# A token-routed transformer kernel: an inverse root moved from GpSimd to VectorE, a weight matrix loaded expert by expert, and three PSUM banks for the second gate

## The chip, the cores and the metric

The chip is a Trainium2. The program runs on one of its cores, whose engines (TensorE, VectorE, ScalarE, GpSimd and SyncE) each work through an instruction stream of their own in order and meet only at semaphores. The metric is the device time of one execution in microseconds, lower being better.

## What is computed

The reference is a small two-layer model over 32 sequences of 144 tokens (16 image patches and 128 text tokens, width 192, so 4608 tokens in all), in fp32:

```
h = concat(patches(x) @ W + b + pos, txt)
h = h + L0_attn(layernorm(h))      # linear attention, 12 heads of 64; q, k, v through small MLPs
h = h + L0_ffn(layernorm(h))       # rmsnorm, 16 experts, best 4 per token, swiglu
h = h + L1_attn(layernorm(h))      # quantised attention
h = h + L1_ffn(layernorm(h))       # 8 experts, best 2 per token, gelu, and a spectral term
...
def _mlp(x, W, b, g, be):
    return jax.nn.gelu(_ln(x @ W + b, g, be), approximate=False)
```

What matters here is the end of L0_attn and the start of each FFN. The attention output of each head of 64 goes through three such MLPs in a row, then through the projection Wo and is added to h. The new row is normalised, gate logits are computed, the best K experts are chosen, and the row is sent to the places of its experts. Each expert then multiplies its rows by two weight matrices.

## The kernel before

The kernel is one program of stages that follow each other, each a block with one stream per engine. The two stages called dispatch are the ones that the change touches: "d0" for layer 0 (with three MLPs, nm = 3, in front) and "d1" for layer 1 (none, nm = 0). Both walk over 36 tiles of 128 tokens in steps j, and in every step each engine does its share for several tiles at different depths.

In d0, step j holds: for MLP n = 0, 1, 2 the tile j - 2n. For one tile and one MLP, TensorE multiplies (`dense`, L899 and L901, into the PSUM tile y with two buffers), ScalarE squares in two halves (L983), VectorE sums the squares per head (L1037, 128x12 results), GpSimd raises the sums to the power -1/2 (`rsqrt`, L1205), VectorE multiplies y by that (L1041, tile z), TensorE transposes z (L912), and ScalarE applies gelu into the tile `big` (L990). VectorE's `normalise` holds the sum and the multiplication back to back, so that it stands still between them until GpSimd's result is there. After the three MLPs TensorE projects (`project`, L923), VectorE adds and takes moments (L1049 to L1053), GpSimd makes the inverse deviation of four tiles at once (`rstd`, L1210), VectorE normalises (L1072 to L1078), TensorE transposes the row (`turn_rows`, L933), ScalarE copies it (`copy_rows`, L997), TensorE makes the logits (`gate`, L941), VectorE adds their bias (`logits`, L1082) and, once per four tiles, chooses experts (`choose`, L1094 to L1107). TensorE then counts the choices (`count`, L950) and VectorE turns the counts into places (`places`, L1113 to L1122). ScalarE repeats the row K times (`repeat`, L1003) and GpSimd sends it with K indirect DMAs (`send`, L1219 and L1224). Rows to be sent have two buffers: `repeat` and `send` of tile i wait until the DMAs of tile i - 2 have landed.

The order within a step is written out by hand for every engine. On VectorE it is normalise(0), logits, normalise(1), places, normalise(2), add, deviations, norm, choose. On GpSimd it is rsqrt(0), the first half of the sends, rsqrt(1), the second half, rsqrt(2), rstd. On TensorE it is dense(0), gate, turn(2), dense(1), turn(0), count, dense(2), turn(1), project, turn_rows.

The tile `big` holds the attention output, 768 columns for each token tile, and later the first expert matrix w1 of layer 0, which takes 1536 columns for each of 16 experts. SyncE's stream of d0 (`loads`) issues the constants, the reload of h, 51 fills of the send area, and then waits until 32 tiles are projected before it issues w1 (L2027) and its bias row (L2028). The stage `experts` waits for w1, the bias row and w2 before it starts (`w_in`), and issues w2 itself.

In both dispatch stages one PSUM bank, gps, takes turned rows, logits and counts by turns. So `turn_rows` of a tile waits for the logits of the tile before, and `count` of a group waits for the logits of the first tile after the group.

Of the kernel before, what the change touches and what calls it, by code (L numbers as in the profile page):

```python
# [25 lines left out]
U32 = mybir.dt.uint32  # L26
# [3 lines left out]
P = 128  # L30
B, N, NIMG = 32, 144, 16
D = 192
DC = D // 2
# [766 lines left out]
TG = 4  # L800
# [4 lines left out]
def dispatch(m, tag, src, mlps, chunks, names, h, spare, rms, E, K, cols, G, slots, weight, comb, expert, at_row, sp_work):  # L805
# [16 lines left out]
    item = {q: of for of, q in dense_at.items()}  # L822
    xs = m.xs[0 if rms else 1]
    xs_zero = m.xs_zero[0 if rms else 1]
    with ExitStack() as c:
        sb = lambda name, shape, dt=F32: m.sb(c, tag + name, shape, dt)
        if nm:
            sq = sb("sq", [P, 2, NH, HD + 1])
            ss = sb("ss", [P, 4, NH])
            rs = sb("rs", [P, 4, NH])  # L830
            z = sb("z", [P, 4, HP, P])
# [30 lines left out]
        gps = m.psum(c, tag + "gps", [P, 512])  # L862
# [8 lines left out]
        with m.nc.Block() as block:  # L871
# [19 lines left out]
            def _(pe):  # L891
# [34 lines left out]
                def turn_rows(i):  # L926
                    pe.wait_ge(t_ok, i + 1)
                    if i >= 1:
                        pe.wait_ge(lg_ok, i)
                    if i > TG:  # L930
                        pe.wait_ge(rb_ok, (i - 1) // TG)
                    for k in range(2):
                        mm = pe.transpose(gps[0:DC, k * P:(k + 1) * P], tr[:, i % 8, k * DC:(k + 1) * DC], m.ident[:])  # L933
                    mm.then_inc(gt_mm, 1)

                def gate(i):
                    if i == 0:
                        pe.wait_ge(g_in, 48)
                    pe.wait_ge(tT_ok, i + 1)
                    for k in range(2):  # L940
                        mm = pe.matmul(gps[:, 256:256 + cols], tT[:, i % 2, k, :], gw[:, k, :], start=(k == 0), stop=(k == 1))  # L941
                    mm.then_inc(gd_mm, 1)

                def count(g):
                    pe.wait_ge(sel_ok, g + 1)
                    pe.wait_ge(lg_ok, min(TG * g + TG + 1, NT))
                    if g == 0:
                        pe.wait_ge(r_in, 8 * 16)
                    for k, by in enumerate((tri, ones)):
                        mm = pe.matmul(gps[:, k * 64:k * 64 + TG * E], by[:], sel[:].rearrange("p t e -> p (t e)"),  # L950
                                       start=True, stop=True)
                    mm.then_inc(pre_mm, 1)
# [23 lines left out]
            def _(act):  # L976
# [16 lines left out]
                def copy_rows(i):  # L993
                    act.wait_ge(gt_mm, i + 1)
                    if i >= 2:
                        act.wait_ge(gd_mm, i - 1)
                    act.activation(tT[:, i % 2], gps[0:DC, 0:2 * P].rearrange("p (c n) -> p c n", c=2), ACT.Copy).then_inc(tT_ok, 1)  # L997
# [26 lines left out]
            def _(dve):  # L1024
# [6 lines left out]

                def normalise(n, i):
                    q = dense_at[n, i]
                    dve.wait_ge(sq_ok, 2 * q + 2)
                    if q == 0:
                        dve.wait_ge(eps_ok, 1)
                    dve.tensor_reduce(ss[:, q % 4, :], sq[:, q % 2], AX, ALU.add).then_inc(ss_ok, 1)  # L1037
                    dve.wait_ge(rs_ok, q + 1)
                    if q >= 4:
                        dve.wait_ge(tp_ok, 2 * turn_at[item[q - 4]] + 2)  # L1040
                    dve.tensor_tensor(z[:, q % 4].rearrange("p (a b) (e d) -> p a (b e) d", a=2, d=HD),  # L1041
                                      y[:, q % 2, :, 0:384].rearrange("p a (h d) -> p a h d", d=HD),
                                      rs[:, q % 4, :].rearrange("p (a h) -> p a h", a=2).unsqueeze(3).to_broadcast([P, 2, 6, HD]),
                                      ALU.mult).then_inc(z_ok, 1)
# [35 lines left out]
                def logits(i):  # L1080
                    dve.wait_ge(gd_mm, i + 1)
                    dve.tensor_tensor(G[:, i, :], gps[:, 256:256 + cols], gb[:], ALU.add).then_inc(lg_ok, 1)  # L1082
# [26 lines left out]
                def places(g):  # L1109
                    t = slice(TG * g, TG * g + TG)  # L1110
                    dve.wait_ge(pre_mm, g + 1)
                    for k in range(TG):
                        link(dve.tensor_tensor(run[:, TG * g + k + 1, :], run[:, TG * g + k, :],  # L1113
                                               gps[:, 64 + k * E:64 + (k + 1) * E], ALU.add))
                    dve.tensor_tensor(pos[:], run[:, t, :], gps[:, 0:TG * E].rearrange("p (t e) -> p t e", e=E),
# [74 lines left out]
            def _(pool):  # L1190
# [36 lines left out]
                for j in range(steps + 1):  # L1227
# [4 lines left out]
                    for n in range(1, nm):  # L1232
                        if inside(j - 2 * n):
                            rsqrt(n, j - 2 * n)
# [18 lines left out]
def experts(m, tag, xs, E, C, gated, tiles, w1, w2, w_in, expert, at_row, w2_name=None, beside=None):  # L1253
# [7 lines left out]
    with ExitStack() as c:  # L1261
# [19 lines left out]
        with m.nc.Block() as block:  # L1281
# [42 lines left out]
            def _(pe):  # L1324
                pe.wait_ge(ones_ok, 1)
                pe.wait_ge(w_in, 48)
# [637 lines left out]
def model(nc, ins, out):  # L1964
    with ExitStack() as ctx:
# [22 lines left out]
        with ExitStack() as moe:  # L1988
# [33 lines left out]
            def loads(sp, p_mm):  # L2022
# [3 lines left out]
                sp.wait_ge(p_mm, E0 * 2 * 768 // (HP * P))  # L2026
                sp.dma_start(w1[0:DC], m.ins["w1_0"][0:DC]).then_inc(w_in, 16)  # L2027
# [6 lines left out]
            with ExitStack() as c:  # L2034
                w2 = m.sb(c, "w2_0", [P, E0, I0 // P, D])
                experts(m, "x0", m.xs[0], E0, I0 // P, True, SLOT0, w1, w2, w_in, expert, at_row, "w2_0")
            gather(m, "ga0", m.h, weight, comb, E0, K0, 0, stats)
        m.recycle()
        with ExitStack() as moe:
# [21 lines left out]
            experts(m, "x1", m.xs[1], E1, I1 // P, False, SLOT1, w1, w2, w_in, expert, at_row,  # L2061
# [115 lines left out]
```

## Time and profile before

| | us |
|---|---|
| three runs | 3103.84, 3107.21, 3108.68 |
| median | 3107.21 |
| profiled execution, its own time | 3104.51 |
| span of the profiled execution | 3102.7 |

The mean clock granted to TensorE in the span was 0.857 of full speed. By engine, TensorE's matmuls are busy for 2560.4 us (83%), VectorE for 1673.8 (54%), ScalarE for 1119.4 (36%) and GpSimd for 992.8 (32%). The stages lie about so: embedding, attention keys, state and queries from 0 to 646 us, d0 from 646 to 1390, the experts of layer 0 to 2090, their gather to 2167, the layer-1 attention to 2393, d1 to 2580, the experts of layer 1 to about 3050, and the last gather. A busy share over the whole span says little on any one of them. In each stage the question is which engine stands still, what ends its wait, and whether anything later in the stage is pushed by it.

### The profile page before, as it was taken

What the parts mean: (1) busy time and instruction counts of PE and PEld (TensorE: products, weight loads), DVE (VectorE), ACT (ScalarE), POOL (GpSimd) and SP (SyncE); (2) the same over time, 40 slices, a digit from 0 to 9 for tenths busy, and PEclk for the clock granted to TensorE, in tenths of its full rate; (3) what the DMA queues carried; (4) which work ended last, traced back from release to release, by engine and by line L of the source; (5) the groups of instructions that cost most, each with busy time, mean ns of one, the idle gap of its engine ahead of it and who ended that gap; (6) DMA issues with size and microseconds to landing.
All of it is one profiled execution on the core that took longest, in us unless ns stands there. A gap on an engine that the chain in (4) does not pass through costs nothing. (4 is left out here: it accounts for less than half of the span.)

```text
span 3102.7 us, 53844 instructions
## 1 busy us (share of the span) xinstructions
PE 2560.4 (83%) x14441; PEld 2027.2 (65%) x14442; DVE 1673.8 (54%) x4345; ACT 1119.4 (36%) x2283; POOL 992.8 (32%) x1145
## 2 busy tenths in 40 slices
PE   4997699958887887518999999985687676999996
PEld 2975599946766666406776777762676554777773
DVE  6785366624454455344555555549898654333335
ACT  2264233314444444213333333332575122333332
POOL 0044111135456666462222222220233562222220
PEclk6997799968888888658999999995898557999995
DMA  4973200069200000622111111116001411111104
GB/s 144 298 216 92 75 14 13 13 199 307 76 10 23 25 22 26 146 79 85 48 47 46 48 46 47 47 36 183 7 1 29 130 51 41 37 38 37 36 30 142
DMA packets 201609, 231.68 MB, mean 75 GB/s; under 512 B 18349, under 2 KB 186063, under 8 KB 200555
## 3 DMA queue, kind: packets, MB, share of 16 engines
q1 hardware_dynamic: 178956, 184.73, 21.2%
q0 software_dynamic: 21888, 44.97, 4.3%
q8 instruction: 69, 1.13, 0.2%
q10 hardware_dynamic: 640, 0.39, 0.1%
q14 instruction: 56, 0.46, 0.0%
HBM read 86.24 MB, written 143.36 MB: 74 GB/s over the span
## 5 line engine op out<-in xcount | busy, mean ns | idle before, releaser
L1346 PE MATMUL x0hps<-big,x0xT 96*128 (+1 forms) x1280 | 475.7, 494 | 0.0
L1317 POOL DMA_INDIRECT expert_out<-x0y,x0at x160 | 155.4, 972 | 492.8 <-ACT x0y L1413 254.4
L1205 POOL TENSOR_TENSOR d0rs<-d0ss,half 128x12 f32<-128x12 f32 x108 | 246.6, 2283 | 194.8 <-DVE d0ss L1037 193.9
L1346 PEld LDWEIGHTS x0hps<-big,x0xT 96*128 96x128 f32 (+1 forms) x1280 | 219.4, 191 | 93.5 <-issue 1.8
L1041 DVE TENSOR_TENSOR d0z<-d0y,d0rs 128x768 f32<-128x768 f32 x108 | 103.4, 957 | 318.4 <-POOL d0rs L1205 318.4
L901 PE MATMUL d0y<-mlp_w,big 128*128 128x128 f32 x1296 | 244.8, 336 | 0.0
L1346 PE MATMUL x1hps<-w,x1xT 97*128 (+1 forms) x640 | 235.6, 491 | 0.0
L901 PEld LDWEIGHTS d0y<-mlp_w,big 128*128 128x128 f32 x1296 | 197.0, 228 | 45.8 <-issue 45.8
L1420 DVE TENSOR_SCALAR region<-x0hps 128x384 f32<-128x384 f32 x160 | 89.2, 557 | 203.1 <-PE x0hps L1346 203.0
L983 ACT ACTIVATE d0sq<-d0y 128x384 f32<-128x384 f32 x216 | 106.1, 491 | 242.4 <-PE d0y L901 239.5
L1366 PEld LDWEIGHTS x0yps<-w,big 128*128 128x128 f32 x960 | 164.5, 189 | 44.1 <-issue 1.8
L1317 POOL DMA_INDIRECT expert_out<-x1y,x1at x80 | 77.6, 970 | 344.9 <-ACT x1y L1413 219.5
L1366 PE MATMUL x0yps<-w,big 128*128 x960 | 182.5, 326 | 1.3 <-ACT big L1393 1.3
L1366 PEld LDWEIGHTS x1yps<-w,x1aT 128*128 128x128 f32 x960 | 160.0, 190 | 23.0 <-issue 1.9
L1366 PE MATMUL x1yps<-w,x1aT 128*128 x960 | 169.3, 326 | 1.5 <-DVE x1aT L1436 1.5
L912 PE MATMUL d0tp<-ident,d0z 128*128 128x128 f32 x648 | 113.9, 324 | 65.7 <-DVE d0z L1041 65.0
L990 ACT ACTIVATE big<-d0tp,mlp_be,mlp_g 128x384 f32<-128x384 f32 x216 | 135.4, 668 | 80.7 <-PE d0tp L912 79.0
L1224 POOL DMA_INDIRECT slot_rows<-d0row,slots x144 | 145.3, 1009 | 43.5 <-issue 33.2
L1422 DVE TENSOR_TENSOR region<-region 128x384 f32<-128x384 f32 x160 | 89.3, 558 | 124.5 <-ACT region L1400 124.5
L1436 DVE COPY x1aT<-x1aps 128x384 f32<-128x384 f32 x80 | 44.6, 557 | 196.9 <-PE x1aps L1356 196.9
L1393 ACT ACTIVATE big<-x0aps 128x384 f32<-128x384 f32 x160 | 78.5, 491 | 190.0 <-PE x0aps L1356 190.0
L912 PEld LDWEIGHTS d0tp<-ident,d0z 128*128 128x128 f32 x648 | 94.5, 171 | 69.1 <-DVE d0z L1041 68.1
(400 smaller groups left out, 5385.2 us busy)
## 6 DMA issues: line engine op xcount, KB each, us to landing
slot_rows<-empty SPq DMA_DIRECT2D x111, 772.0 KB, 10.2
x0xin<-slot_rows SPq DMA_DIRECT2D x160, 96.5 KB, 1.9
w<-in_w SPq DMA_DIRECT2D x3, 4608.0 KB, 13.9
ga0g<-expert_out SPq DMA_DIRECT2D x36, 384.0 KB, 3.7
big<-in_w SPq DMA_DIRECT2D x1, 9216.0 KB, 48.8
x1xin<-slot_rows SPq DMA_DIRECT2D x80, 96.5 KB, 1.9
ga1g<-expert_out SPq DMA_DIRECT2D x36, 192.0 KB, 3.1
h<-h_in SPq DMA_DIRECT2D x1, 3456.0 KB, 9.6
```

Source lines behind the costliest of these rows:

```text
L901: mm = pe.matmul(y[:, q % 2, a, k * P:(k + 1) * P], src(i, 3 * a + k), m.mlp_w[:, mlps[n], :], start=False, stop=(k == 2))
L912: mm = pe.transpose(tp[:, a, k * P:(k + 1) * P], z[:, q % 4, 3 * a + k, :], m.ident[:])
L983: act.activation(sq[:, q % 2, 6 * a:6 * a + 6, 0:HD], y[:, q % 2, a, 0:384].rearrange("p (h d) -> p h d", d=HD), ACT.Square).then_inc(sq_o ...
L990: act.activation(src(i, slice(3 * a, 3 * a + 3)), tp[:, a, 0:384].rearrange("p (h n) -> p h n", n=P), ACT.Gelu, bias=m.mlp_be[:, at:at + 1 ...
L1041: dve.tensor_tensor(z[:, q % 4].rearrange("p (a b) (e d) -> p a (b e) d", a=2, d=HD), y[:, q % 2, :, 0:384].rearrange("p a (h d) -> p a h ...
L1205: pool.tensor_tensor(rs[:, q % 4, :], ss[:, q % 4, :], m.half[:], ALU.pow).then_inc(rs_ok, 1)
L1224: pool.indirect_dma_start(out=xs, out_offset=bass.IndirectOffsetOnAxis(ap=slots[:, i, k:k + 1], axis=0), in_=row[:, i % RS, k, :], in_offs ...
L1317: pool.indirect_dma_start(out=m.ys, out_offset=bass.IndirectOffsetOnAxis(ap=at[:, s:s + 1], axis=0), in_=y[:, s % 2, :], in_offset=None).t ...
L1346: mm = pe.matmul(hps[:, s, half, 0:HW], xT[0:r, s, k, :], w1[0:r, e, k, half * HW:(half + 1) * HW], start=(k == 0), stop=(k == 1))
L1366: mm = pe.matmul(yps[:, 0:D], aT[:, s, k, :], w2[:, e, k, :], start=(k == 0), stop=(k == C - 1))
L1420: dve.tensor_scalar(glu[:, s, :], hps[:, s, 0, 0:HW], 7.0, None, ALU.min).then_inc(glu_ok, 1)
L1422: dve.tensor_tensor(sig[:, s, :], glu[:, s, :], sig[:, s, :], ALU.mult).then_inc(prod_ok, 1)
```

## The change

Three parts.

First, the inverse root of the last of the three MLPs (n = 2) leaves GpSimd. VectorE computes it itself between the sum and the multiplication: a guess from the exponent by a shift and a subtraction on the bits, then three Newton steps of three instructions, eleven linked instructions on 128x12 in all. The other two MLPs keep GpSimd's power; `pow_at` counts these alone.

Second, w1 of layer 0 is loaded in sixteen transfers, one per expert, each issued when the two token tiles that lie in its columns are projected. The bias row follows the last of them. `experts` waits for the larger count.

Third, in d1 only, turned rows and logits go round three PSUM banks and the counts have a bank of their own. `turn_rows` waits for the logits of three tiles before, and `count` no longer waits for logits.

```diff
     item = {q: of for of, q in dense_at.items()}
+    pow_at, done = {}, 0
+    for q in range(len(item)):
+        pow_at[q] = done
+        done += item[q][0] < nm - 1
...
         pps = m.psum(c, tag + "pps", [P, 512])
-        gps = m.psum(c, tag + "gps", [P, 512])
+        banks = 1 if nm else 3
+        gps = m.psum(c, tag + "gps", [P, banks, 512])
+        cps = gps[:, 0, :] if nm else m.psum(c, tag + "cps", [P, 512])[:]
...
                 def turn_rows(i):
                     pe.wait_ge(t_ok, i + 1)
-                    if i >= 1:
-                        pe.wait_ge(lg_ok, i)
-                    if i > TG:
+                    if i >= banks:
+                        pe.wait_ge(lg_ok, i - banks + 1)
+                    if nm and i > TG:
                         pe.wait_ge(rb_ok, (i - 1) // TG)
                     for k in range(2):
-                        mm = pe.transpose(gps[0:DC, k * P:(k + 1) * P], tr[:, i % 8, k * DC:(k + 1) * DC], m.ident[:])
+                        mm = pe.transpose(gps[0:DC, i % banks, k * P:(k + 1) * P], tr[:, i % 8, k * DC:(k + 1) * DC], m.ident[:])
                     mm.then_inc(gt_mm, 1)
 
...
                 def count(g):
                     pe.wait_ge(sel_ok, g + 1)
-                    pe.wait_ge(lg_ok, min(TG * g + TG + 1, NT))
+                    if nm:
+                        pe.wait_ge(lg_ok, min(TG * g + TG + 1, NT))
+                    elif g >= 1:
+                        pe.wait_ge(rb_ok, g)
                     if g == 0:
                         pe.wait_ge(r_in, 8 * 16)
                     for k, by in enumerate((tri, ones)):
-                        mm = pe.matmul(gps[:, k * 64:k * 64 + TG * E], by[:], sel[:].rearrange("p t e -> p (t e)"),
+                        mm = pe.matmul(cps[:, k * 64:k * 64 + TG * E], by[:], sel[:].rearrange("p t e -> p (t e)"),
                                        start=True, stop=True)
                     mm.then_inc(pre_mm, 1)
...
+                def inverse_root(y, x):
+
+                    link(dve.tensor_scalar(guess[:], x.bitcast(U32), 1, None, ALU.logical_shift_right))
+                    link(dve.tensor_scalar(y.bitcast(U32), guess[:], -1.0, float(0x5f3759df), ALU.mult, ALU.add))
+                    for _ in range(3):
+                        link(dve.tensor_tensor(root[:], y, y, ALU.mult))
+                        link(dve.scalar_tensor_tensor(out=root[:], in0=root[:], scalar=-0.5, in1=x, op0=ALU.mult, op1=ALU.mult))
+                        link(dve.scalar_tensor_tensor(out=y, in0=root[:], scalar=1.5, in1=y, op0=ALU.add, op1=ALU.mult))
+
                 def normalise(n, i):
                     q = dense_at[n, i]
                     dve.wait_ge(sq_ok, 2 * q + 2)
                     if q == 0:
                         dve.wait_ge(eps_ok, 1)
                     dve.tensor_reduce(ss[:, q % 4, :], sq[:, q % 2], AX, ALU.add).then_inc(ss_ok, 1)
-                    dve.wait_ge(rs_ok, q + 1)
+                    if n == nm - 1:
+                        dve.wait_ge(ss_ok, q + 1)
+                        inverse_root(rs[:, q % 4, :], ss[:, q % 4, :])
+                    else:
+                        dve.wait_ge(rs_ok, pow_at[q] + 1)
                     if q >= 4:
                         dve.wait_ge(tp_ok, 2 * turn_at[item[q - 4]] + 2)
...
                 def logits(i):
                     dve.wait_ge(gd_mm, i + 1)
-                    dve.tensor_tensor(G[:, i, :], gps[:, 256:256 + cols], gb[:], ALU.add).then_inc(lg_ok, 1)
+                    dve.tensor_tensor(G[:, i, :], gps[:, i % banks, 256:256 + cols], gb[:], ALU.add).then_inc(lg_ok, 1)
...
                     dve.wait_ge(pre_mm, g + 1)
                     for k in range(TG):
                         link(dve.tensor_tensor(run[:, TG * g + k + 1, :], run[:, TG * g + k, :],
-                                               gps[:, 64 + k * E:64 + (k + 1) * E], ALU.add))
-                    dve.tensor_tensor(pos[:], run[:, t, :], gps[:, 0:TG * E].rearrange("p (t e) -> p t e", e=E),
+                                               cps[:, 64 + k * E:64 + (k + 1) * E], ALU.add))
+                    dve.tensor_tensor(pos[:], run[:, t, :], cps[:, 0:TG * E].rearrange("p (t e) -> p t e", e=E),
                                       ALU.add).then_inc(rb_ok, 1)
...
                     for n in range(1, nm):
-                        if inside(j - 2 * n):
+                        if n < nm - 1 and inside(j - 2 * n):
                             rsqrt(n, j - 2 * n)
                         if n == 1 and inside(j - LROW - 1):
                             send(j - LROW - 1, 1)
...
-                pe.wait_ge(w_in, 48)
+                pe.wait_ge(w_in, w_count)
...
                 fill(m, sp, 0, 60, m.fills[0])
                 fill(m, sp, 1, 0, m.fills[1])
-                sp.wait_ge(p_mm, E0 * 2 * 768 // (HP * P))
-                sp.dma_start(w1[0:DC], m.ins["w1_0"][0:DC]).then_inc(w_in, 16)
+                for e in range(E0):
+                    sp.wait_ge(p_mm, 2 * e + 2)
+                    sp.dma_start(w1[0:DC, e], m.ins["w1_0"][0:DC, e]).then_inc(w_in, 16)
                 sp.dma_start(w1[DC:DC + 1], m.ins["w1_0"][DC:DC + 1]).then_inc(w_in, 16)
...
-                experts(m, "x0", m.xs[0], E0, I0 // P, True, SLOT0, w1, w2, w_in, expert, at_row, "w2_0")
+                experts(m, "x0", m.xs[0], E0, I0 // P, True, SLOT0, w1, w2, w_in, expert, at_row, 16 * (E0 + 2), "w2_0")
...
-            experts(m, "x1", m.xs[1], E1, I1 // P, False, SLOT1, w1, w2, w_in, expert, at_row,
+            experts(m, "x1", m.xs[1], E1, I1 // P, False, SLOT1, w1, w2, w_in, expert, at_row, 48,
```

## Rows read from the trace of the kernel before

**Rows 1.** Windows: length, busy us (instructions) per engine, granted clock, DMA share, GB/s

```profile
1045.00:1114.00 69.00, 55.92 (x316) 46.39 (x316) 34.81 (x78) 30.40 (x57) 45.34 (x34) 0.85 0.07 24
...
1295.00:1308.00 13.00, 0.00 (x0) 0.00 (x0) 0.00 (x0) 0.00 (x0) 0.00 (x0) 0.57 0.84 174
```

**Rows 2.** Waits of VectorE, 684 to 1282 us: waiter, releaser, total us, times, longest

```profile
DVE d0z L1041 <- POOL d0rs L1205: 318.4, 108, 33.8
DVE d0ss L1037 <- ACT d0sq L983: 15.6, 12, 4.2
```

**Rows 3.** Timeline: start us, length us, engine, line, operation [idle before, releaser]

```profile
749.26 0.96 DVE L1041 TENSOR_TENSOR d0z<-d0y,d0rs 128x768 f32<-128x768 f32 x1 [2.38 <-POOL d0rs L1205]
...
1001.30 0.49 ACT L983 ACTIVATE d0sq<-d0y 128x384 f32<-128x384 f32 x1 [0.58 <-PE d0y L901]
...
1005.44 0.96 DVE L1037 TENSOR_REDUCE d0ss<-d0sq 128x12 f32<-128x780 f32 x1
...
1014.74 0.95 DVE L1037 TENSOR_REDUCE d0ss<-d0sq 128x12 f32<-128x780 f32 x1
...
1015.37 0.96 POOL L1224 DMA_INDIRECT slot_rows<-d0row,slots  x1 [0.30 <-issue]
...
1016.35 2.30 POOL L1205 TENSOR_TENSOR d0rs<-d0ss,half 128x12 f32<-128x12 f32 x1
...
1018.69 0.96 DVE L1041 TENSOR_TENSOR d0z<-d0y,d0rs 128x768 f32<-128x768 f32 x1 [2.99 <-POOL d0rs L1205]
...
1271.26 0.96 DVE L1041 TENSOR_TENSOR d0z<-d0y,d0rs 128x768 f32<-128x768 f32 x1 [6.42 <-POOL d0rs L1205]
```

**Rows 4.** Timeline of VectorE: small linked instructions, the nearest to a Newton step

```profile
1325.28 0.23 DVE L1102 TENSOR_TENSOR d0pre<-d0pre,d0ngt 128x64 f32<-128x64 f32 x1
1325.54 0.23 DVE L1103 SCALAR_TENSOR_TENSOR d0eq<-d0pre,d0eq 128x64 f32<-128x64 f32 x1
...
1328.09 0.79 DVE L1113 TENSOR_TENSOR d0run<-d0run,d0gps 128x16 f32<-128x16 f32 x4 [1.27 <-PE d0gps L950]
...
1349.60 0.33 DVE L1165 TENSOR_SCALAR d0jump<-d0ntile 1x16 f32<-1x16 f32 x1
```

**Rows 5.** DMA issues: tile, queue, count, KB each, median us to landing

```profile
big<-in_w SPq DMA_DIRECT2D x1, 9216.0 KB, 48.8
...
big<-in_w SPq DMA_DIRECT2D x1, 96.0 KB, 49.8
```

**Rows 6.** Timeline of the end of d0

```profile
1257.81 0.35 SPq L2027 DMA_DIRECT2D big<-in_w  x1
...
1267.93 0.96 POOL L1224 DMA_INDIRECT slot_rows<-d0row,slots  x1 [0.30 <-issue]
...
1292.34 0.63 PE L933 MATMUL d0gps<-ident,region 128*96 128x128 f32 x2
...
1308.29 0.19 POOL L1219 COPY d0row<-d0place 128x4 uint32<-128x4 uint32 x1 [26.55 <-DMA slot_rows<-d0row,slots]
1308.32 0.84 ACT L1003 ACTIVATE d0row<-region 128x768 f32<-128x768 f32 x1 [26.90 <-DMA slot_rows<-d0row,slots]
...
1315.25 0.98 POOL L1224 DMA_INDIRECT slot_rows<-d0row,slots  x1 [0.28 <-POOL d0row L1219]
...
1381.80 0.96 POOL L1224 DMA_INDIRECT slot_rows<-d0row,slots  x1 [0.28 <-POOL d0row L1219]
```

**Rows 7.** Waits of all engines in d1, 2415 to 2560 us

```profile
PE d1gps L950 <- DVE logits L1082: 12.2, 7, 1.9
```

**Rows 8.** Timeline of one group's end in d1, and of GpSimd near d1's end

```profile
2483.04 0.19 DVE L1104 TENSOR_TENSOR d1sel<-d1gt,d1eq 128x32 f32<-128x32 f32 x1
...
2484.14 0.61 PE L950 MATMUL d1gps<-d1sel,d1tri 128*128 128x32 f32 x2 [1.94 <-DVE logits L1082]
...
2485.21 0.75 DVE L1113 TENSOR_TENSOR d1run<-d1run,d1gps 128x8 f32<-128x8 f32 x4 [1.22 <-PE d1gps L950]
...
2551.48 0.96 POOL L1224 DMA_INDIRECT slot_rows<-d1row,slots  x1 [1.03 <-ACT d1row L1003]
```

More of the change, by code:

```diff
@@ L830, in dispatch @@
             rs = sb("rs", [P, 4, NH])
+            guess, root = sb("guess", [P, NH], U32), sb("root", [P, NH])
             z = sb("z", [P, 4, HP, P])
@@ L940, in gate @@
                     for k in range(2):
-                        mm = pe.matmul(gps[:, 256:256 + cols], tT[:, i % 2, k, :], gw[:, k, :], start=(k == 0), stop=(k == 1))
+                        mm = pe.matmul(gps[:, i % banks, 256:256 + cols], tT[:, i % 2, k, :], gw[:, k, :], start=(k == 0), stop=(k == 1))
                     mm.then_inc(gd_mm, 1)
@@ L996, in copy_rows @@
                         act.wait_ge(gd_mm, i - 1)
-                    act.activation(tT[:, i % 2], gps[0:DC, 0:2 * P].rearrange("p (c n) -> p c n", c=2), ACT.Copy).then_inc(tT_ok, 1)
+                    act.activation(tT[:, i % 2], gps[0:DC, i % banks, 0:2 * P].rearrange("p (c n) -> p c n", c=2), ACT.Copy).then_inc(tT_ok, 1)
                 def repeat(i):
@@ L1250, in len_of, with experts @@
     return t[:].shape[1]
-def experts(m, tag, xs, E, C, gated, tiles, w1, w2, w_in, expert, at_row, w2_name=None, beside=None):
+def experts(m, tag, xs, E, C, gated, tiles, w1, w2, w_in, expert, at_row, w_count, w2_name=None, beside=None):
     I = C * P
```

## The prediction, made before the changed kernel was run

> **What bounds the kernel now.** I read the windows first, because the shares over the whole span mix stages. In the middle of d0 (the first of [rows 1]) TensorE's matmuls fill 55.9 of 69 us, VectorE only 34.8 and GpSimd 45.3: by busy time TensorE looks like the bound. The waits say otherwise [rows 2]. VectorE stands 318.4 us in 108 waits for GpSimd's powers, and only 15.6 us for ScalarE's squares. Hardly anything else holds it, so d0 is one chain through VectorE: sum, wait for the power, multiply, next sum. A wait shortened here is worth its time as long as the squares are ready early enough.
>
> Then the end of d0 [rows 6]. At 1281.7 us GpSimd and ScalarE both begin a wait of 26.6 and 26.9 us for the DMAs of the sends of two tiles earlier. The last of those was issued at 1267.9, and they landed at 1308.2. That is just after the first expert matrix landed, which SyncE had issued at 1257.8 and which took 48.8 us [rows 5, 6]. In the window 1295 to 1308 no engine does anything and the DMA moves 174 GB/s (the second of [rows 1]). After it GpSimd is the bound: thirteen tiles of sends follow one another, the last from 1381.80.
>
> In d1 TensorE goes round project, turn, wait for the copy, gate. Once per group of four tiles it stops for VectorE's choice, and counts only after the next tile's logits [rows 7, 8].
>
> All sums are made against the profiled execution, 3104.5 us. It lies 2.7 below the median of the three runs, 3107.2.
>
> **Part one, the inverse root on VectorE.** It takes 36 powers (2.30 us each) off GpSimd and puts 36 x 11 = 396 small instructions on VectorE. The price of a link is the distance of two starts, since each waits for the one before. Four links at 128x16 take 0.79, that is (0.79 - 0.16) / 3 = 0.21. At 128x64 it is 1325.54 - 1325.28 = 0.26 [rows 4]. No row has a bit shift, or a float result written as an integer. A shift reads and writes as many elements as its neighbours, so I give all eleven 0.205. The bounds are 0.16, the bare length with no pause behind it, and 0.26. That makes 0.04 + 11 x 0.205 = 2.30 us from the end of the sum to the multiplication, with bounds 1.8 and 2.9.
>
> What stands there now is not the same in every step. The timeline gives the 36 waits of the last MLP as follows. Thirteen are 2.38 (the first of [rows 3]): until tile 12 no sends are in GpSimd's way. Sixteen are 2.99 or 3.00 like that at 1018.69: the sum ends at 15.69 but GpSimd is in its second send until 16.33 and begins the power at 16.35, so 0.66 of the wait is queueing behind the sends [rows 3]. Five, in the steps that hold `places`, are 2.42. The last but one is 6.42 (the last of [rows 3]), since near the end GpSimd has all four sends ahead of that power. The last is again 2.42. With 2.30 in their place the savings are 13 x 0.09 + 16 x 0.70 + 5 x 0.12 + 4.1 + 0.1 = 17.1 us. So the root itself saves next to nothing against 2.38; what is saved is the queue behind the sends.
>
> What is late next is the first sum of the following step, which needs ScalarE's squares, that is TensorE. At 1005.44 that sum started 3.65 us after its squares had ended, at 1001.30 + 0.49 [rows 3]. Read off in the same way over the sixteen steps in question this slack lies between 0.5 and 6.3, mostly above 1.4, against 0.7 that it must give. It is short where TensorE has the lower clock. I take 85% of the 11.2 and the rest whole: 15.3 us. The bounds with dear and cheap links are 17.1 - 36 x 0.6 = -4 and 17.1 + 36 x 0.5 = +35. GpSimd gets 2.3 us of room per step, but its other powers start when VectorE's sum or its own first two sends are done, and neither moves: nothing there.
>
> **Part two, the matrix in sixteen transfers.** Fifteen of the sixteen leave before 1257 us, one per two steps, some 34 us apart on average. Each is 576 KB, a sixteenth of 48.8 = 3.05 us [rows 5]. A send waits for the one two steps before it, so a delay of 3 to 5 us is hidden by some 28 us. The cover would be gone if sends waited for one another directly. The waits on `p_mm` queue nothing on SyncE but the transfers themselves. After tile 31 only 576 KB and the bias row are left, and the stall of 26.6 us has no cause left.
>
> Not all of it comes back, because during the stall VectorE and TensorE did work which now has to be waited for. ScalarE's `repeat` of the next tile (24) stands behind its copy of a turned row, and TensorE turned that row at 1292.34 to 1292.97 [rows 6]. With copy (0.38) and repeat (0.84) the sends of tile 24 can start at about 1294.5 in the old timing. They started at 1315.25 [rows 6]. That is 20.7 us, and behind it GpSimd's sends keep their pace, (1381.80 - 1315.25) / 11 = 6.05 us per tile. I take 20.5; bounds 15 (another step bound by TensorE at the lower clock) and 26.5 (the whole stall). The w2 load and the start of the experts keep their distance to the end of d0.
>
> The bias row lands 49.8 us after its issue, but it was queued behind the matrix [rows 5]. Alone it costs between 1.4 us (its landing less that of the matrix, with the 0.4 between the issues) and 49.8. I take the low end: from 1295 to 1308 the DMA still moved 13 us x 174 GB/s = 2.3 MB [rows 1], which is the matrix and not a row of 96 KB.
>
> These sends and the matrix are in different queues. The Trainium skill, DMA: Bandwidth & Descriptors, section Queues, rings and completion order, states that each DMA engine goes round its queues packet by packet. By that rule a send would get its turn beside the matrix and the wait of 26.6 us would have another cause; what the time would then be is rival three. The trace disagrees so far: sends issued within 11 us of the transfer's start landed after its end [rows 6].
>
> **Part three, three banks in d1.** Turning three tiles ahead brings nothing: TensorE's stream has `gate` of a tile right behind its `turn_rows`, so the wait for the copy stays. What goes is the wait of `count` for logits. Seven of nine counts are released by them [rows 7]. The choice was ready at 2483.04 + 0.19 = 2483.23; the count started at 2484.14, 0.91 later [rows 8]. Less 0.09 to react, that is 0.82 on TensorE. VectorE waited 1.22 for this count right behind the logits (the third of [rows 8]), so it takes the 0.82 too and nothing else is late. 7 x 0.82 = 5.7 us. GpSimd's last eight tiles of sends start on a row that ScalarE has just written (2551.48), so the end of d1 moves by the same. Bounds 3 and 8.
>
> **The sum.** 15.3 + 20.5 + 5.7 = 41.5 us. 3104.5 - 41.5 = 3063.0 for an execution like the profiled one; put to the median, 3107.2 - 41.5 = 3065.7. I say 3065.
>
> **Rivals,** all put to the median.
> 1. TensorE takes over in d0: it is busy 56 of 69 us, and the squares are late wherever its clock is low. Part one then gives only the end, about 5 us: 3107 - 5 - 20.5 - 5.7 = 3076. For it speaks the slack of 0.5 in one step; against it the 13 us that TensorE idles in those 69.
> 2. Everything comes back: the whole stall and all of the root. 3107 - 17 - 26.5 - 5.7 = 3058, and with links at 0.185, halfway to the cheap bound, 8 us less: 3050.
> 3. The stall isn't the matrix but something that stays, the bias row in its single partition. Then part two gives nothing: 3107 - 15.3 - 5.7 = 3086. The 2.3 MB moved in the window of the stall speak against it.
> 4. Slower: the eleven links run just while GpSimd issues its sends, and VectorE's small instructions are longer there. One took 0.33 (the last of [rows 4]). Parts two and three give 26.2 and the old waits average 2.78, with 36 of them; the change loses from a gap of 2.78 + 26.2 / 36 = 3.5 us, or 0.32 per link. At 0.4 per link the gap is 4.4 and the time 3107 + 36 x 1.65 - 26.2 = 3140. Against it: the other links of rows 4 ran beside sends too, at 0.21 and 0.26.
> 5. Each transfer that falls in the time of the sends holds them for its 3.05 us on the path. Sends run from 906 us on, when eleven or twelve tiles are projected, so ten or eleven transfers count: 3065 + 31 = 3096. The two-step distance of the sends speaks against it.
>
> **How the numbers follow.** Forecast 0.52, rival one 0.17, rival two 0.16, rival three 0.08, rival four 0.03, rival five 0.04. A measurement of this kernel can tell 0.2% from no change, about 6 us. Faster by more than that: 0.94; within it 0.03, for what lies between the cases; slower 0.03. The range for 8 in 10 goes from rival two with its cheaper links to rival three: 3048 to 3087.
>
> **What would show it.** Right: between the sum (`d0ss`) and the multiplication of the last MLP eleven instructions with starts 0.2 apart and a gap near 2.3 in every step; the other two MLPs with their waits as before. The waits of `d0ss` for the squares grow, from 15.6 us to not more than 20. No wait of over 5 us of GpSimd for sends near the end of d0, and sixteen issues on SyncE spread from 790 us on. In d1 the counts are released by `d1sel`, none by logits. Wrong: if the steps of d0 keep their length although the gaps are shorter (rival one), if the bias row takes tens of us to land alone (three), if links are 0.3 apart (four), or if the clock granted in the expert stages, which the change doesn't touch, comes out otherwise.

## The result, and the profile of the changed kernel

| | before | changed |
|---|---|---|
| median, us | 3105.53 (4 runs) | 3062.73 (3057.92 to 3065.70, 4 runs) |
| ratio, 95% interval | | 0.9862 (0.9842 to 0.9881) |
| profiled execution, its own time / span | 3104.5 / 3102.7 | 3064.61 / 3062.8 |
| forecast | | 3065 (3048 to 3087) |

The change saves 42.9 us, between 37 and 49. The forecast of 3065 was 2.3 us too high. That the total came out does not make each term right: the cause given for the largest term was wrong.

The profile page of the changed kernel, part 1 (busy time, share of the span, instructions):

```profile
PE 2541.7 (83%) x14441; PEld 2012.6 (66%) x14442; DVE 1745.5 (57%) x4741; ACT 1119.4 (37%) x2283; POOL 912.7 (30%) x1109
```

Windows of the changed kernel, with the columns of [rows 1]:

```profile
1045.00:1114.00 69.00, 56.16 (x322) 46.99 (x322) 42.95 (x122) 31.02 (x57) 37.73 (x31) 0.85 0.14 42
```

Beside the first of [rows 1], VectorE has gone from 34.8 to 43.0 us busy in these 69 us and GpSimd from 45.3 to 37.7. TensorE has hardly moved. The waits of VectorE from 684 to 1270 us, as in [rows 2]:

```profile
DVE d0z L1064 <- POOL d0rs L1228: 219.1, 72, 33.5
DVE d0ss L1056 <- ACT d0sq L993: 15.6, 13, 4.2
```

Thirty-six waits for powers are gone and the other two MLPs still have theirs. The sums wait no longer for the squares than before, 15.6 us in both, where the forecast had these waits grow towards 20. So ScalarE and TensorE took hardly anything of VectorE's shorter step back.

Timeline of one root in the middle of d0 (start, length, engine, line, operation):

```profile
1012.18 0.95 DVE L1056 TENSOR_REDUCE d0ss<-d0sq 128x12 f32<-128x780 f32 x1
1012.81 0.96 POOL L1247 DMA_INDIRECT slot_rows<-d0row,slots  x1 [0.30 <-issue]
1013.17 0.17 DVE L1044 TENSOR_SCALAR d0guess<-d0ss 128x12 uint32<-128x12 uint32 x1
1013.37 0.37 DVE L1045 TENSOR_SCALAR d0rs<-d0guess 128x12 uint32<-128x12 uint32 x1
1013.78 0.17 DVE L1047 TENSOR_TENSOR d0root<-d0rs 128x12 f32<-128x12 f32 x1
1013.99 0.17 DVE L1048 SCALAR_TENSOR_TENSOR d0root<-d0root,d0ss 128x12 f32<-128x12 f32 x1
...
1015.62 0.96 DVE L1064 TENSOR_TENSOR d0z<-d0y,d0rs 128x768 f32<-128x768 f32 x1
```

Links start 0.2 us apart, as forecast, except behind the guess (L1045). It takes 0.37 us in 16 of the 36 roots and 0.17 in the others. In these roots the gap from the sum to `z` is 1015.62 - 1013.13 = 2.49 instead of 2.30.

The matrix's DMA issues, as in [rows 5], and the end of d0, as in [rows 6]:

```profile
big<-in_w SPq DMA_DIRECT2D x16, 576.0 KB, 4.3
```

```profile
1268.92 0.96 DVE L1064 TENSOR_TENSOR d0z<-d0y,d0rs 128x768 f32<-128x768 f32 x1
...
1282.07 0.98 POOL L1247 DMA_INDIRECT slot_rows<-d0row,slots  x1 [7.99 <-ACT d0row L1013]
...
1288.39 0.84 ACT L1013 ACTIVATE d0row<-region 128x768 f32<-128x768 f32 x1 [1.05 <-DMA slot_rows<-d0row,slots]
1288.57 0.18 POOL L1242 COPY d0row<-d0place 128x4 uint32<-128x4 uint32 x1
...
1348.01 0.46 POOL L1242 COPY d0row<-d0place 128x4 uint32<-128x4 uint32 x1
```

The sixteen transfers of the matrix land in 4.3 us each (the slowest in 8.6) and the bias row in 7.0. GpSimd no longer waits for landed sends. ScalarE does, ten times from 1287 us on, but for 9.1 us at the most instead of 26.9. There GpSimd's sends set the pace, and the kernel before has the same waits behind its stall. What took the place of the stall is one wait of 7.99 us for ScalarE's row, whose copy stands behind the copy of a turned row (until 1280.57). That is the chain by which the forecast had the sends of tile 24 start.

In d1, the waits of TensorE from 2382 to 2525 us and a timeline of one group's end, as in [rows 7, 8]:

```profile
PE d1cps L960 <- DVE d1sel L1127: 10.4, 9, 2.2
```

```profile
2446.95 0.19 DVE L1127 TENSOR_TENSOR d1sel<-d1gt,d1eq 128x32 f32<-128x32 f32 x1
2447.20 0.63 PE L960 MATMUL d1cps<-d1sel,d1tri 128*128 128x32 f32 x2 [1.51 <-DVE d1sel L1127]
...
2447.66 0.17 DVE L1105 TENSOR_TENSOR logits<-d1gps,d1gb 128x9 f32<-128x9 f32 x1
```

All nine counts are now released by the choice, 0.06 us after its end, and the logits come later.

Where the 39.9 us between the two spans lie is read off by places that both kernels have, before less after. The last `z` comes 1281.77 - 1268.92 = 12.9 us earlier. The copy of the last tile of d0 comes 1381.11 - 1348.01 = 33.1 earlier. From the first weight load of d1's project to the first weight load for its experts' outputs (tile `x1yps`) it is 207.4 us before and 202.0 after, 5.4 less. Read this way the root has brought 12.9, the matrix 33.1 - 12.9 = 20.2, and the banks 5.4. The remaining 1.4 lies in between. The expert stages themselves are unchanged: the last stretch is 499.8 us before and 499.5 after.

How far one trace can be trusted here shows when stretches with the same instructions are laid side by side in the traces of the experiments below. From the first sum of d0 to the last `z`, three kernels with GpSimd's power in all MLPs took 630.3 to 632.8 us, and seven with the new root in the last MLP 611.4 to 617.8. The means are 15.9 us apart, so the root's 12.9 is uncertain by about 3 us. From the last `z` to the copy of the last tile it is 99.3 us before and 79.1 after. The kernels whose matrix comes in sixteen transfers lie between 78.3 and 79.4 there, so this term is firm. The 5.4 of the banks is too: 207.4 to 207.6 us in the three kernels without them, 201.1 to 203.4 in the ten with them.

### The profile page after: what moved, and what is told of

It reads as the page before. It is cut to its first block and busy times, and to the rows that moved or that the text cites. A ratio compares the mean times of both kernels' runs of the same rounds, so it can differ in the third digit from the quotient of the medians.

```text
span 3062.8 us, 54181 instructions
## 1 busy us (share of the span) xinstructions
PE 2541.7 (83%) x14441; PEld 2012.6 (66%) x14442; DVE 1745.5 (57%) x4741; ACT 1119.4 (37%) x2283; POOL 912.7 (30%) x1109
## 3 DMA queue, kind: packets, MB, share of 16 engines
q1 hardware_dynamic: 180540, 184.73, 20.9%
q0 software_dynamic: 21888, 44.97, 4.3%
## 5 line engine op out<-in xcount | busy, mean ns | idle before, releaser
L1228 POOL TENSOR_TENSOR d0rs<-d0ss,half 128x12 f32<-128x12 f32 x72 | 164.6, 2285 | 239.3 <-DVE d0ss L1056 238.0
L1369 PEld LDWEIGHTS x1hps<-w,x1xT 97*128 97x128 f32 (+1 forms) x640 | 110.1, 192 | 44.3 <-issue 1.7
## 6 DMA issues: line engine op xcount, KB each, us to landing
w<-in_w SPq DMA_DIRECT2D x3, 4608.0 KB, 13.6
```

The costliest lines, as they stand in the source:

```text
L1228: pool.tensor_tensor(rs[:, q % 4, :], ss[:, q % 4, :], m.half[:], ALU.pow).then_inc(rs_ok, 1)
L1369: mm = pe.matmul(hps[:, s, half, 0:HW], xT[0:r, s, k, :], w1[0:r, e, k, half * HW:(half + 1) * HW], start=(k == 0), stop=(k == 1))
```

## The experiments

Diffs are against the changed kernel. Ratios are to the kernel before, run on the same chip. Where two experiments are compared "by the ratios", the difference of their ratios is taken of 3105 us, since their medians can come from different chips.

### Each part alone

The root alone has the matrix whole again and one bank (`banks = 1`, counts in `gps`, and `count` waiting for logits). The other two leave out the parts that their names don't say.

```diff
-                for e in range(E0):
-                    sp.wait_ge(p_mm, 2 * e + 2)
-                    sp.dma_start(w1[0:DC, e], m.ins["w1_0"][0:DC, e]).then_inc(w_in, 16)
+                sp.wait_ge(p_mm, E0 * 2 * 768 // (HP * P))
+                sp.dma_start(w1[0:DC], m.ins["w1_0"][0:DC]).then_inc(w_in, 16)
...
-        banks = 1 if nm else 3
+        banks = 1
```

> The root alone on the kernel before; one late transfer of the matrix and one bank stay. Theory (the parts are terms of one chain through VectorE, and the stall ends when the matrix lands): what the root saves ahead of tile 31's projection moves the matrix's issue, in the changed kernel 1257.8 - 1247.4 = 10.4 us earlier, and the stall swallows what it saves behind that, so d0 ends 10 us earlier: 3105 - 10 = 3095. Rival (the parts simply add): 13 us, 3092. Rival (TensorE takes over in d0): under 5 us, above 3100.

Measured: 3096.19 us, ratio 0.9972 (0.9962 to 0.9981), 8.7 us off. In its trace the matrix is issued at 1245.9 us, 11.9 earlier than before, and GpSimd's stall is longer, 33.9 us. It ends at 1296.6, that is 50.7 us after the issue, where it was 50.5. So the stall swallows what the root saves behind the issue, as expected.

> The matrix in sixteen transfers alone. Theory: the wait of 26.6 us for the sends is gone, d0 ends 20 to 21 us earlier since VectorE's and TensorE's work in the stall is now waited for: 3105 - 20 = 3085; the waits of the last MLP stay at 2.99 and 6.42. Rival (something that stays holds the sends, the bias row): no gain, 3105. Rival (each transfer holds the sends): less than 10 us gained, and waits for sends spread over d0.

Measured: 3083.89 us, 0.9935 (0.9919 to 0.9952), 20.2 us off.

> The banks of d1 alone. Theory: seven counts start 0.8 us earlier, d1 shortens by 5.4 to 5.7 us, d0 keeps its time: 3105 - 5.5 = 3099.5. Rival (turning rows ahead matters too): 8 us or more. Rival (GpSimd's sends bound d1): 0.

Measured: 3100.75 us, 0.9975 (0.9966 to 0.9985), 7.8 us off (4.7 to 10.6).

The three make 36.7 us together and the whole change 42.9, whose interval begins at 37. Within their intervals they add up, and each gives something. The matrix is the largest by far. But the parts are not independent. The root alone lies below its forecast of 15.3 even at the end of its interval (11.8), because it ran beside the stall.

### One late transfer beside the other two parts

The first half of the diff above and nothing else.

> The changed kernel with the matrix in one transfer after tile 31 again. Theory: the stall is back and ends 50.5 us after an issue at 1247.4, so d0 ends 33.1 - 10.4 = 22.7 us later than in the changed kernel: 3063 + 23 = 3086. Rival (parts simply add): 3063 + 20 = 3083.

Measured: 3091.87 us, 0.9961 (0.9948 to 0.9973), and in its trace (waits of GpSimd at the end of d0; DMA issues):

```profile
POOL d0row L1242 <- DMA slot_rows<-d0row,slots: 35.5, 1, 35.5
```

```profile
big<-in_w SPq DMA_DIRECT2D x1, 9216.0 KB, 48.8
...
big<-in_w SPq DMA_DIRECT2D x1, 96.0 KB, 50.3
```

With one transfer the stall is back and longer than before (26.6). GpSimd reaches the wait 15 us after the transfer's issue instead of 24, and is let go 50.6 us after it, as before. By the medians that is 29 us more than the changed kernel, 6 more than expected. In the profiled execution, the fastest of the six, d0 ends 25.8 us later, of which 3.2 is a later start of d0. That leaves 22.6, as expected; where the rest of the median lies is not shown. By the ratios the matrix is worth 0.9961 - 0.9862, or 31 us, beside the other two parts, and 20 alone: the faster root makes the stall dearer. This shows that the transfer is the cause, but not yet whether by its time or by its size.

### Sixteen transfers, but all late

```diff
+                sp.wait_ge(p_mm, E0 * 2 * 768 // (HP * P))
                 for e in range(E0):
-                    sp.wait_ge(p_mm, 2 * e + 2)
```

> The changed kernel with the sixteen transfers all issued after tile 31. It tells whether the size of the transfer or its time makes the stall. Theory (the bytes queued ahead of the sends are what counts): the stall of some 26 us is back and the time is that of one late transfer, 3086. Rival (sends slip between the pieces, as a rule of packets by turns would have it): no wait over 10 us, under 3072.

Measured: 3066.49 us, 0.987 (0.9837 to 0.9904). Its waits of GpSimd, its DMA issues, and a window with the columns of [rows 1]:

```profile
POOL d0row L1242 <- DMA slot_rows<-d0row,slots: 0.2, 1, 0.2
```

```profile
big<-in_w SPq DMA_DIRECT2D x16, 576.0 KB, 18.7
...
big<-in_w SPq DMA_DIRECT2D x1, 96.0 KB, 32.9
```

```profile
1270.00:1280.00 10.00, 6.22 (x22) 5.85 (x23) 7.14 (x30) 1.31 (x2) 3.89 (x5) 0.52 1.03 319
```

Here my theory fell, the one on which the forecast rested too. The same 9216 KB leave after tile 31, between 1248.1 and 1258.5 us, and keep the DMA engines full (share 1.03) beside the sends. The sends pass all the same. To send the matrix early is worth about 1 us in the traces (the first weight load for the product with w1 stands at 1374.5 against 1373.6), and 2.5 by the ratios, whose intervals are wider than that. To cut it is worth the rest. I formed a new theory: what holds the sends is the length of the unbroken piece that a DMA engine works off in one go, 6 KB here (one expert's row of one partition).

### Two late transfers, cut in two ways

Both kernels move the matrix in two transfers of 4608 KB, issued after tile 31. One takes experts 0 to 7 and then 8 to 15:

```diff
+                for e in (0, E0 // 2):
+                    sp.dma_start(w1[0:DC, e:e + E0 // 2], m.ins["w1_0"][0:DC, e:e + E0 // 2]).then_inc(w_in, 16)
```

> The changed kernel, but the matrix of the experts in two transfers of 4608 KB, both issued behind tile 31: experts 0 to 7, then 8 to 15, so that each partition has one piece of 48 KB in a transfer. The single late transfer of 9216 KB (96 KB a partition) made 3091.9 us with GpSimd waiting 35.5 us for sends; sixteen late ones of 576 KB (6 KB a partition) made 3066.5. Theory one, that the length of the unbroken piece holds the DMA engines: 48 KB pieces hold the sends nearly as the 96 KB ones do; the wait of GpSimd for a send is over 15 us, the time 3080 to 3092. Theory two, that one transfer as a whole holds them, whatever its pieces: about half of the stall comes back, 3076 to 3082, the same as with alternate experts. Theory three, that only the number of transfers in flight matters (the more, the quicker the bytes): 3064 to 3072 if two are enough.

The other takes the even experts and then the odd ones:

```diff
+                for e in (0, 1):
+                    sp.dma_start(w1[0:DC, e:E0:2], m.ins["w1_0"][0:DC, e:E0:2]).then_inc(w_in, 16)
```

> As the run with two halves, two transfers of 4608 KB issued behind tile 31, but one takes the even experts and the other the odd ones, so that each partition has eight pieces of 6 KB in a transfer instead of one of 48 KB. Theory one (length of the unbroken piece): the sends get by as with sixteen transfers, GpSimd waits under 3 us for them, 3064 to 3070. Theory two (the transfer as a whole) and theory three (their number): the same time as the two halves, within 4 us.

Measured: the halves 3091.5 us, 0.9947 (0.9927 to 0.9967); the alternate experts 3071.36 us, 0.9882 (0.9863 to 0.9902). Waits of GpSimd at the end of d0 and the profile page's queue of SyncE's transfers (packets, MB, share), first the halves:

```profile
POOL d0row L1242 <- DMA slot_rows<-d0row,slots: 35.2, 1, 35.2
```

```profile
q1 hardware_dynamic: 178972, 184.73, 21.6%
```

and then the alternate experts:

```profile
POOL d0row L1242 <- DMA slot_rows<-d0row,slots: 5.1, 2, 3.3
```

```profile
q1 hardware_dynamic: 180316, 184.73, 21.6%
...
q0 software_dynamic: 21888, 44.97, 4.4%
```

Two transfers of the same size, at the same place and in the same number, differ by 20 us. Only the pieces differ, so the transfer as a whole and the number of transfers are excluded. The alternate experts are 5 us above sixteen late transfers (3.7 by the ratios), 1.4 beyond what I expected, with 5.1 us of waits left against 0.2. That rest I haven't traced further.

The packet counts show the pieces. The alternate experts have 180316 - 178972 = 1344 packets more. That is 1536 - 192: 96 partitions x 16 pieces of 6 KB against 96 x 2 pieces of 48 KB. The one late transfer has 178956 packets, 16 fewer than the halves, which have one transfer more. So its rows of 96 KB are also worked off in pieces of 48 KB, and the halves could not be better.

From this an estimate. 192 pieces over 16 DMA engines are 12 for each, and in 48.8 us [rows 5] one takes 48.8 / 12 = 4.1 us. A 6 KB piece takes an eighth, 0.5 us. The profile page lists 144 + 72 + 160 + 80 = 456 indirect DMAs of GpSimd, so one has 21888 / 456 = 48 packets, three per DMA engine, and the four sends of a tile twelve. If an engine takes one packet from each queue in turn, the four sends of a tile need 12 turns: 49 us beside 48 KB pieces, 6 us beside 6 KB pieces. In the run with one late transfer the first of the awaited four sends began at 1255.4 and GpSimd went on at 1301.0, 45.5 us later.

The turns themselves stand in the traces, as the packets of each queue in a window. The first two lines are the one late transfer from 1276 to 1296 us, the other two the alternate experts from 1270 to 1280:

```profile
q1 hardware_dynamic: 80, 3.93, 89.8%
q0 software_dynamic: 80, 0.16, 4.1%
```

```profile
q1 hardware_dynamic: 366, 2.16, 73.1%
q0 software_dynamic: 346, 0.69, 29.8%
```

The matrix (q1) and the sends (q0) go packet for packet. 80 packets of 3.93 / 80 = 0.049 MB on 16 engines are five rounds in 20 us, 4.0 us each. Beside 6 KB pieces 346 / 16 = 22 rounds fit into 10 us, 0.46 us each. In the first of these runs 137 send packets had gone by 1296, when the matrix was through. The four awaited sends alone have 192, so they ended only behind it.

The Trainium skill, DMA: Bandwidth & Descriptors, section Queues, rings and completion order, states that each DMA engine goes round its queues packet by packet. These runs agree with it; the price of a turn is the piece of the other queue. I had read the same rule against the stall ("the trace disagrees so far"), because sends issued early in the transfer landed only after its end. With turns of 4 us that is just what the rule gives. The trace of the kernel before had the answer, too. During the transfer, from 1258 to 1302 us, it counts 192 matrix packets and 128 of sends:

```profile
q1 hardware_dynamic: 192, 9.44, 99.2%
q0 software_dynamic: 128, 0.30, 3.4%
```

### The price of a link

The loop of the Newton steps runs four times, and twice. With two the root is less exact.

```diff
-                    for _ in range(3):
+                    for _ in range(4):
```

> The changed kernel with a fourth Newton step: three more links of 0.205 us in 36 gaps. Theory (the gap lies on the chain through VectorE in every step): 36 x 0.615 = 22 us more, 3085. Rival (squares are late anyway in many steps): 10 us more or less.

> The changed kernel with two Newton steps instead of three; the root is left less exact. Theory: 36 x 0.615 = 22 us less where the squares are ready, and the first sum of a step had 0.5 to 5.8 us of slack, so most of it: 17 to 20 us, about 3045. Rival (TensorE takes over): the waits of the sums for squares grow by tens of us and less than 10 us is gained.

Measured: four steps 3087.83 us, 0.9938 (0.9912 to 0.9964); two steps 3041.15 us, 0.9789 (0.9757 to 0.9821). In the traces d0's experts begin at 1395.6 us with four steps, 1373.6 with three and 1350.6 with two, so a Newton step costs 22.0 us upward and gives 23.0 downward (23.6 and 22.7 by the ratios). Three links of 0.205 us in 36 roots are 22.1. That they agree so closely is partly chance, since equal stretches of d0 lie up to 6 us apart from trace to trace. But the size is plain: the links of VectorE are on the path that sets d0's end, in both directions. TensorE isn't yet the bound even where the root is 0.6 us shorter: with two steps the sums wait 13.6 us for squares.

### The banks: what turning ahead brings

Only the counts keep a bank of their own; the turned rows share one.

```diff
-        banks = 1 if nm else 3
+        banks = 1
```

> The changed kernel with one bank for turned rows and logits in d1 and only the counts in a bank of their own. Theory (only the wait of the counts mattered): as the changed kernel, d1 within 0.5 us, 3063. Rival (turning ahead matters): d1 longer by 2 us or more.

Measured: 3063.11 us, 0.986 (0.9822 to 0.9897). The same time as the changed kernel. Its waits of TensorE in d1 show a trace of a difference:

```profile
PE d1gps L940 <- DVE logits L1105: 1.6, 4, 0.6
```

The turned rows now wait 1.6 us for logits. Its d1 takes 204.0 us in one trace, where the ten traces with all banks have 201.1 to 203.4 and the three with none of them 207.4 to 207.6. So the counts' bank carries most of the gain, and turning ahead brings 2 us at most.

### The guess that takes 0.37 us

```diff
                     link(dve.tensor_scalar(guess[:], x.bitcast(U32), 1, None, ALU.logical_shift_right))
+                    link(dve.tensor_scalar(guess[:], x.bitcast(U32), 1, None, ALU.logical_shift_right))
```

> The changed kernel with the first instruction of the inverse root (the shift of the bits) written twice, one behind the other, with the same result. In 16 of the 36 roots of the changed kernel the second instruction, the guess, takes 0.37 us instead of 0.17; each of these begins 0.56 to 0.58 us after a send of GpSimd has begun. Now the repeated shift begins there, and the guess some 0.2 us later. Theory one, the moment in the send counts and not the instruction: in those steps the repeated shift takes about 0.37 us and the guess 0.17. Theory two, the guess alone is open to it (an integer result out of arithmetic that is not): the shift stays at 0.17 us, the guess is at 0.17 or up to 0.37 wherever it falls in a send. Either way a link of 0.205 us is added to 36 roots: 3063 plus up to 7, so 3066 to 3071.

Measured: 3069.53 us, 0.9882 (0.9853 to 0.9911). Its timeline:

```profile
1016.35 0.96 POOL L1248 DMA_INDIRECT slot_rows<-d0row,slots  x1 [0.30 <-issue]
1016.71 0.17 DVE L1044 TENSOR_SCALAR d0guess<-d0ss 128x12 uint32<-128x12 uint32 x1
1016.92 0.37 DVE L1045 TENSOR_SCALAR d0guess<-d0ss 128x12 uint32<-128x12 uint32 x1
1017.32 0.17 DVE L1046 TENSOR_SCALAR d0rs<-d0guess 128x12 uint32<-128x12 uint32 x1
```

The repeated shift, 0.57 us after the send's start, takes 0.36 to 0.38 us in 16 roots; the guess behind it takes 0.17 in all 36. So theory one holds: the moment within the send counts, not this instruction.

### The root of the second MLP on VectorE as well

```diff
-                    if n == nm - 1:
+                    if n in (1, 2):
                         dve.wait_ge(ss_ok, q + 1)
                         inverse_root(rs[:, q % 4, :], ss[:, q % 4, :])
```

and the same choice where GpSimd's powers are issued and counted.

> The changed kernel with the inverse root on VectorE for the second MLP of d0 too (the first stays on GpSimd). The gap of VectorE from the sum to z in that MLP is 3.15 to 3.19 us with GpSimd's power and should become 2.3 to 2.5 as in the last MLP: 0.7 to 0.85 us in each of some 24 steps that have this MLP, 15 to 20 us off, 3043 to 3048 if VectorE still sets the step. Rival, TensorE or ScalarE sets the step from some point on: half of that or less, 3053 to 3063. Rival, GpSimd's wait was what its sends overlapped with and nothing is gained: 3063.

Measured: 3048.69 us, 0.9812 (0.9796 to 0.9828), better than both kernels. A window of it, its waits of VectorE and a part of its timeline:

```profile
900.00:1240.00 340.00, 277.15 (x1641) 229.22 (x1640) 261.76 (x878) 159.44 (x292) 142.31 (x134) 0.86 0.15 45
```

```profile
DVE d0z L1064 <- POOL d0rs L1228: 118.2, 36, 33.6
DVE d0ss L1056 <- ACT d0sq L993: 17.0, 15, 4.2
```

```profile
1017.47 0.24 DVE L1047 TENSOR_TENSOR d0root<-d0rs 128x12 f32<-128x12 f32 x1
1017.50 0.96 POOL L1247 DMA_INDIRECT slot_rows<-d0row,slots  x1 [0.30 <-issue]
```

In these 340 us VectorE is busy for 261.8 and GpSimd for 142.3. From 684 to 1270 us the sums wait 17.0 us for squares, hardly more than before. The gap from sum to `z` is 2.32 us on the mean in the second MLP, where the changed kernel has 2.81, and 2.30 instead of 2.39 in the last. That is 36 x (0.49 + 0.09) = 20.9 us, and d0's experts begin 1373.6 - 1353.6 = 20.0 earlier, 1.4 of it by an earlier start of d0. By the medians it is 14.0 us less than the changed kernel (15.5 by the ratios), and 3048.69 is 0.7 beyond the slow edge of what I expected; the profiled execution was the fastest of the four. No instruction of the root takes 0.37 us here: the roots meet the sends at other moments, and the longest link is 0.25, others 0.24 like the one shown, during which a send starts.

## Why the forecast came out, point by point

**What bounds the kernel: right.** One chain through VectorE, with room in TensorE, although TensorE is busy 56 of 69 us. The runs with fewer and with more Newton steps show it.

**The root: mechanism right, one term mis-sized.** I forecast 15.3 us; the pair of traces gives 12.9, the means over ten traces 15.9. The gaps before add up to 99.9 us by the prediction's own list. Eleven links at 0.205 would have left 36 x 2.30 = 82.8, a saving of 17.1. The trace after has 86.1, a saving of 13.8. The difference is the sixteen roots beside sends with 0.20 more (3.2 us): the step "I give all eleven 0.205" failed for one link of the eleven. How much of the 13.8 the next step took back can't be read, since the spread from trace to trace is larger than my allowance of 1.8. That the total still came near 15.3 is no proof of that allowance. Why the means give 2 us more than the gaps is open.

**The matrix: size right, cause wrong.** Forecast 20.5 us, in the traces 20.2, alone 20.2 (14.9 to 25.2). The route by which I sized it held: not the whole stall of 26.6, since ScalarE's row becomes the next wait. But the step "after tile 31 only 576 KB and the bias row are left, and the stall has no cause left" named the wrong cause. With all 9216 KB left after tile 31 there was no stall either. The change cut the rows of 96 KB into pieces of 6 KB, and this did it. My forecast was saved by luck, because the change did both at once. The sum also took the three parts as independent, and the root alone, beside the stall, gave 8.7. I had set the number of bytes still to be moved as the cause without asking what two queues on the same DMA engines do to each other, and had put the rule of packets by turns aside on a reading of landing times alone. The packet counts of the same trace bear the rule out. A transfer of 576 KB lands in 4.3 us, where I had 3.05; nothing waits for it.

**The bias row: right.** It lands in 7.0 us, between my 1.4 and 49.8 and near the low end, and nothing waits for it. Rival three falls.

**The banks: right.** Forecast 5.7 us, in the traces 5.4, alone 7.8 (4.7 to 10.6). The count now starts 0.06 us behind the choice, where it took 0.91 [rows 8]. Turning ahead I priced at nothing; it brings at most 2 us.

**The rivals.** TensorE takes over (3076): falls with the two-step run, which got its whole 22 us. Everything comes back (3058 or 3050): falls, the wait for ScalarE's row took its place. Dear links (3140): its mechanism exists, one link in sixteen roots is 0.20 longer, but ten of the eleven are not. Transfers that hold the sends (3096): the changed kernel issues one of 6 KB pieces every two steps, and no wait of GpSimd for sends shows it.

## What to carry to other kernels

A large load that shares the DMA engines with small transfers on the path is to be judged by its unbroken pieces, not only by its bytes and its start: here 48 KB pieces held the sends for 35 us, and 6 KB pieces in as many transfers for 5. Where a change moves a thing in time and cuts it at once, run the cut without the move before saying which did it. In a chain of small dependent instructions, price a link by the distance of two starts and multiply by the roots on the path; here that gave 22.1 us for a Newton step, and the traces 22.0 and 23.0. Before an effect of a few us is read from two traces, lay equal stretches of several traces side by side.

## What the runs showed that I had not expected

The stall follows the piece: 35.5 us with one transfer, 35.2 with two of 48 KB pieces, 5.1 with two of 6 KB pieces, 0.2 with sixteen.

A shift or guess (`tensor_scalar` from SBUF to SBUF) that begins 0.56 to 0.58 us after one of GpSimd's sends takes 0.37 us instead of 0.17. In the trace with two MLPs' roots, 37 `tensor_tensor` instructions of the same size begin 0.52 to 0.65 us after a send, eight of them at 0.56 or 0.57, and all take 0.17. So the moment alone is not enough; the instruction counts too. The slow ones work on uint32 and these on f32, and no run parts the kind of the instruction from the type of its numbers. The Trainium skill, SBUF — State Buffer, section Who interferes with whom, states that VectorE and GpSimd share a pair of ports which one holds for its whole instruction, and that `tensor_scalar` can take it where `tensor_tensor` takes at most its read side. These traces agree with that split, 0.37 against 0.17 (0.35 to 0.38 over the sixteen). That GpSimd writes a send's descriptors at that moment is not shown here.
